# An LSTM on one core: gates f, g and i in PSUM banks of their own, and TensorE's steps without a loop

**Trace summary.** The page is one execution under the profiler, slowest core; times in us unless marked ns, Lnnn a source line. Parts: engine busy times, 40 slices in busy tenths (PEclk is TensorE's granted clock), DMA queues, the critical chain, the costliest instruction groups (busy, mean ns, idle before and its releaser), DMA issues.

```text
span 2000.3 us, 119054 instructions
## 1 busy us (share of the span) xinstructions
PE 1962.6 (98%) x46044; PEld 1854.6 (93%) x46044; DVE 1369.5 (68%) x9747; ACT 617.5 (31%) x4099; POOL 5.1 (0%) x8
## 2 busy tenths in 40 slices
PE   7999999999999999999999999999999999999997
PEld 7999999999999999999999999999999999999986
DVE  5666666666666666666666666666666666666666
ACT  2333333333333333333333333333333333333332
POOL 1000000000000000000000000000000000000000
DMA  2000000000000000000000000000000000000000
GB/s 86 0 0 0 0 0 0 0 0 0 0 0 0 0 0 0 0 0 0 0 21 0 0 0 0 0 0 0 0 0 10 0 0 0 0 0 0 0 10 5
DMA packets 1719, 6.63 MB, mean 3 GB/s; under 512 B 416, under 2 KB 672, under 8 KB 1568
## 3 DMA queue, kind: packets, MB, share of 16 engines
q1 hardware_dynamic: 1696, 6.30, 0.8%
HBM read 4.20 MB, written 2.10 MB: 3 GB/s over the span
## 4 chain that ended last, share of the span: by engine, by line
PE 96%; issue 1%; DVE 1%; ACT 1%; POOLq 0%; DMA 0%; SPq 0%; POOL 0%; DVEq 0%
PE xw_ps L241 24%; PE o_ps L235 16%; PE f_ps L219 13%; PE gi_ps L227 11%; PE gi_ps L219 11%; PE o_ps L211 9%; PE f_ps L227 6%; PE f_ps L200 3%; PE f_ps L197 2%; PE gi_ps L197 1%; PE gi_ps L200 1%; POOLq L43 0%; DMA wh_sb<-w_h 0%; DVE c_ps L450 0%; DVE gi_sum_ps L436 0%
## 5 line engine op out<-in xcount | busy, mean ns | idle before, releaser
L241 PE MATMUL xw_ps<-x_sb,wx_sb 128*128 (+1 forms) x2016 | 618.9, 402 | 11.4 <-DVE wx_sb L338 6.7
L241 PEld LDWEIGHTS xw_ps<-x_sb,wx_sb 128*128 128x128 f32 x2016 | 520.8, 320 | 17.8 <-DVE wx_sb L338 6.7
L317 ACT ACTIVATE tanh_f<-f_sum_ps 128x4 f32<-128x4 f32 x1024 | 177.4, 173 | 1076.6 <-DVE f_sum_ps L431 1076.6
L219 PE MATMUL gi_ps<-h_parts,w_lo 128*128 128x4 f16 x8184 | 469.2, 166 | 0.0
L219 PEld LDWEIGHTS gi_ps<-h_parts,w_lo 128*128 128x128 f16 x8184 | 376.4, 104 | 0.0
L227 PE MATMUL gi_ps<-h_parts,w_hi 128*128 128x8 f16 x8184 | 360.8, 167 | 0.0
L235 PE MATMUL o_ps<-h_parts,w_hi 128*128 128x2 f16 x8184 | 359.8, 165 | 0.0
L211 PE MATMUL o_ps<-xw_sb,ident 128*128 (+1 forms) x3072 | 338.3, 177 | 2.5
L431 DVE TENSOR_REDUCE f_sum_ps<-f_ps 128x4 f32<-128x8 f32 x1024 | 178.6, 174 | 204.2 <-PE f_ps L227 180.6
L227 PEld LDWEIGHTS gi_ps<-h_parts,w_hi 128*128 128x128 f16 x8184 | 297.4, 104 | 0.0
L235 PEld LDWEIGHTS o_ps<-h_parts,w_hi 128*128 128x128 f16 x8184 | 297.4, 104 | 0.0
(11 more groups left out here) (57 smaller groups left out, 2658.4 us busy)
## 6 DMA issues: line engine op xcount, KB each, us to landing
x_sb<-x_p SPq DMA_DIRECT2D x1, 1984.0 KB, 11.1
wx_sb<-w_x SPq DMA_DIRECT2D x1, 1024.0 KB, 4.9
wh_sb<-w_h SPq DMA_DIRECT2D x1, 1024.0 KB, 6.7
out_p<-out_sb SPq DMA_DIRECT2D x1, 1020.0 KB, 4.0
out_p<-out_sb SPq DMA_DIRECT2D x1, 512.0 KB, 2.7
out_p<-out_sb SPq DMA_DIRECT2D x1, 448.0 KB, 2.5
out_p<-out_sb SPq DMA_DIRECT2D x1, 68.0 KB, 1.6
x_sb<-x_p SPq DMA_DIRECT2D x1, 64.0 KB, 4.7
```

Of the source, the lines that this page charges most:

```text
L219: pe.matmul(out, w_tile(w_lo, m, g, k), h_parts[:, k, 0:1].to_broadcast(out.shape), start=False, stop=False, skip_group_check=True)
L241: return pe.matmul(xw_ps[:, chunk * n * B:(chunk + 1) * n * B], w_tile(wx_sb, m, g, k), x_sb[:, ts, k, :], start=(k == 0), stop=(k == KD - 1))
L317: act.activation(tanh_f[:], f_sum, ACT.Tanh, scale=unscale_reg).then_inc(tanh_f_done, 1)
```

**Old kernel.**

| | before |
|---|---|
| median of 3 runs | 1998.55 us (1995.73 to 1999.82) |
| the profiled execution, its own time | 2002.13 us |
| its span | 2000.3 us |
| granted TensorE clock, mean | 1.0 |
| PE busy | 1962.6 us (98%), 46044 matmuls |
| weight loads (PEld) busy | 1854.6 us (93%) |
| DVE busy | 1369.5 us (68%) |
| ACT busy | 617.5 us (31%) |
| instruction fetches by DMA | 0.28 MB and 0.05 MB |
| one step, from one add_f (L431) to the next | 1.91 us |
| idle time of DVE ahead of add_f in an ordinary step | 0.29 us |

**Reference program.**

```python
xW = jnp.einsum('ntd,dg->ntg', x, Wx) + b
c0 = jnp.zeros_like(h0)

def step(carry, xw_t):
    prev_h, prev_c = carry
    a = xw_t + prev_h @ Wh
    i = jax.nn.sigmoid(a[:, :Hdim])
    f = jax.nn.sigmoid(a[:, Hdim:2 * Hdim])
    o = jax.nn.sigmoid(a[:, 2 * Hdim:3 * Hdim])
    g = jnp.tanh(a[:, 3 * Hdim:])
    next_c = f * prev_c + i * g
    next_h = o * jnp.tanh(next_c)
    return ((next_h, next_c), next_h)
_, hs = jax.lax.scan(step, (h0, c0), jnp.swapaxes(xW, 0, 1))
return x + jnp.swapaxes(hs, 0, 1)
```

**Modification.** Gates g and i, which shared a bank in three slots (g, i, g), get banks of their own. The banks of f and g have three columns side by side for each result, one for each bf16 part of the input, so that one identity matmul puts all three in; the sums on VectorE then add three columns. Gate i is built like o: twelve weight matmuls into one column, three identity matmuls for the input, and ScalarE reads PSUM without a sum on VectorE. TensorE's order in a step is f, g, i, o. Some pairs of semaphores that one instruction waited for become one that counts both. The input parts, which had a place for each step of the sequence, lie in a ring of 16 steps, and are cut in halves of 8 steps. All of TensorE's steps are written out, with addresses known when the program is built. The diff, cut to its core:

```diff
-        xw_sb = sb("xw_sb", [P, R, M, SLOTS, U, X_PARTS, B], BF16)
...
+        xw_sb = sb("xw_sb", [P, M, 2, SLOTS, HALF, X_PARTS, B], BF16)
+        xw_whole = sb("xw_whole", [P, R, 2, C, HALF, B])
...
-        f_ps = f_bank[:, 0:M * 2 * B].rearrange("p (m j s b) -> p m j s b", m=M, j=1, s=2)
-        gi_ps = gi_bank[:, 0:M * 3 * 2 * B].rearrange("p (m j s b) -> p m j s b", m=M, j=3, s=2)
-        o_ps = o_bank[:, 0:M * B].rearrange("p (m j b) -> p m j b", m=M, j=1)
+        f_ps, g_ps = (a[:, 0:M * X_PARTS * B].rearrange("p (m s b) -> p m s b", m=M, s=X_PARTS)
+                      for a in (f_bank, g_bank))
+        i_ps, o_ps = (a[:, 0:M * B].rearrange("p (m j b) -> p m j b", m=M, j=1) for a in (i_bank, o_bank))
...
         scan_out = c_bank[:, 0:N * 3]
...
+        scan_g = scan_in[:].rearrange("p n e s -> p n (e s)")[:, :, 1:4:2]
+        scan_i = scan_flat[:, 2::6]
         scan_carry = scan_flat[:, 5::6]
...
-
         @block.tensor
         def _(pe):
-            def put_parts(ps, slots, r, u, start):
-
-                of = xw_sb[:, r, :, slots, u]
-                pe.matmul(ps.rearrange("p m j s b -> p m j (s b)"), ident[:],
-                          of[:, :, :, 0:2].rearrange("p m j s b -> p m j (s b)"),
-                          start=start, stop=False, skip_group_check=True)
-                return pe.matmul(ps[:, :, :, 0], ident[:], of[:, :, :, 2], start=False, stop=not start,
-                                 skip_group_check=True)
-
-            def put_f(r, u, start):
-                return put_parts(f_ps, slice(F, F + 1), r, u, start)
-
-            def put_gi(r, u, start):
-                return put_parts(gi_ps, slice(G, G_AGAIN + 1), r, u, start)
-
-            def put_o(r, u, start):
+            def put_beside(ps, g, u, start):
+
+                return pe.matmul(ps.rearrange("p m s b -> p m (s b)"), ident[:],
+                                 xw_sb[:, :, u // HALF, g, u % HALF].rearrange("p m s b -> p m (s b)"),
+                                 start=start, stop=not start, skip_group_check=True)
+
+            def put_one(ps, g, u, start):
                 for part in range(X_PARTS):
-                    mm = pe.matmul(o_ps, ident[:], xw_sb[:, r, :, O:O + 1, u, part], start=(start and part == 0),
+                    mm = pe.matmul(ps, ident[:], xw_sb[:, :, u // HALF, g:g + 1, u % HALF, part], start=(start and part == 0),
                                    stop=(not start and part == X_PARTS - 1), skip_group_check=True)
                 return mm
...
-            def low_weights(g, halves=range(M)):
+            def low_weights(ps, g):
+                for k in range(M):
+                    for m in range(M):
+                        pe.matmul(ps[:, m, 0], w_tile(w_lo, m, g, k), h_parts[:, k, 0],
+                                  start=False, stop=False, skip_group_check=True)
+
+            def both_parts(ps, g):
+                for k in range(M):
+                    for m in range(M):
+                        mm = pe.matmul(ps[:, m, 0:2].rearrange("p s b -> p (s b)"), w_tile(w_hi, m, g, k),
+                                       h_parts[:, k].rearrange("p s b -> p (s b)"),
+                                       start=False, stop=(k == M - 1), skip_group_check=True)
+                return mm
+
+            def one_part(ps, w, g, part, stop=False, halves=range(M)):
                 for k in halves:
                     for m in range(M):
-                        out = gate_ps(m, g)[:, :, 0]
-                        pe.matmul(out, w_tile(w_lo, m, g, k), h_parts[:, k, 0:1].to_broadcast(out.shape),
-                                  start=False, stop=False, skip_group_check=True)
-
-            def high_weights(g):
-                for k in range(M):
-                    for m in range(M):
-                        out = gate_ps(m, g).rearrange("p j s b -> p j (s b)")
-                        both = h_parts[:, k].rearrange("p s b -> p (s b)")
-                        mm = pe.matmul(out, w_tile(w_hi, m, g, k), both.unsqueeze(1).to_broadcast(out.shape),
-                                       start=False, stop=(k == M - 1), skip_group_check=True)
-                return mm
-
-            def o_weights():
-                for w, part in ((w_lo, 0), (w_hi, 0), (w_hi, 1)):
-                    for k in range(M):
-                        for m in range(M):
-                            mm = pe.matmul(o_ps[:, m, 0], w_tile(w, m, O, k), h_parts[:, k, part],
-                                           start=False, stop=(part == 1 and k == M - 1), skip_group_check=True)
+                        mm = pe.matmul(ps[:, m, 0], w_tile(w, m, g, k), h_parts[:, k, part],
+                                       start=False, stop=(stop and k == M - 1), skip_group_check=True)
                 return mm
...
-                r_next, u_next = r + (u + 1) // U, (u + 1) % U
-                if u == U - 1:
-                    pe.wait_ge(xw_cut, r + 2)
+                u_next = (u + 1) % U
+                if u_next % HALF == 0:
+                    pe.wait_ge(xw_cut, 2 * r + u // HALF + 2)
                 pe.wait_ge(f_sum_done, t + 1)
-                put_f(r_next, u_next, True)
+                put_beside(f_ps, F, u_next, True)
                 if inputs:
 
                     if u == 0:
-                        pe.wait_ge(xw_whole_done, M * (r + AHEAD))
-                    mm = input_product(u // KD, u % KD, bass.ds((r + AHEAD) * U + LAG, U), U)
+                        pe.wait_ge(xw_whole_done, 2 * M * (r + AHEAD))
+                    mm = input_product(u // KD, u % KD, slice((r + AHEAD) * U + LAG, (r + AHEAD + 1) * U + LAG), U)
                     if u >= U - M:
                         mm.then_inc(xw_done, 1)
-                pe.wait_ge(gi_sum_done, t + 1)
-                put_gi(r_next, u_next, True)
+                pe.wait_ge(g_sum_done, t + 1)
+                put_beside(g_ps, G, u_next, True)
+                pe.wait_ge(cell_in_done, 2 * (t + 1))
+                put_one(i_ps, I, u_next, True)
                 pe.wait_ge(tanh_o_done, t + 1)
-                put_o(r_next, u_next, True)
+                put_one(o_ps, O, u_next, True)
                 pe.wait_ge(h_hi_done, t + 1)
-                low_weights(F)
-                low_weights(G)
-                low_weights(I, range(1))
+                low_weights(f_ps, F)
+                low_weights(g_ps, G)
+                one_part(i_ps, w_hi, I, 0, halves=range(1))
                 pe.wait_ge(h_lo_done, t + 1)
-                high_weights(F).then_inc(f_done, 1)
-                low_weights(I, range(1, M))
-                high_weights(G)
-                high_weights(I).then_inc(gi_done, 1)
-                o_weights().then_inc(o_done, 1)
+                both_parts(f_ps, F).then_inc(f_done, 1)
+                both_parts(g_ps, G).then_inc(g_done, 1)
+                one_part(i_ps, w_hi, I, 0, halves=range(1, M))
+                one_part(i_ps, w_lo, I, 0)
+                one_part(i_ps, w_hi, I, 1, True).then_inc(i_done, 1)
+                one_part(o_ps, w_hi, O, 0)
+                one_part(o_ps, w_lo, O, 0)
+                one_part(o_ps, w_hi, O, 1, True).then_inc(o_done, 1)
...
+            put_one(o_ps, O, 0, False).then_inc(o_done, 1)
             pe.wait_ge(w_lo_done, 1)
             pe.wait_ge(x_rest_in, 16)
-            with pe.Fori(0, R - AHEAD) as r:
-                for u in range(U):
-                    step(r, u, True)
-            for t in range((R - AHEAD) * U, T - 1):
-                step(t // U, t % U, False)
+            for t in range(T - 1):
+                step(t // U, t % U, t < (R - AHEAD) * U)
 
         @block.scalar
...
                 act.activation(tanh_f[:], f_sum, ACT.Tanh, scale=unscale_reg).then_inc(tanh_f_done, 1)
-                act.wait_ge(gi_sum_done, t + 1)
-                act.activation(scan_gig.rearrange("p (m b) e -> p m b e", b=B),
-                               gi_sum.rearrange("p m j b -> p m b j"), ACT.Tanh, scale=unscale_reg)\
-                   .then_inc(tanh_gi_done, 1)
+                act.wait_ge(g_sum_done, t + 1)
+                act.activation(scan_g, g_sum[:].unsqueeze(2).to_broadcast(scan_g.shape), ACT.Tanh, scale=unscale_reg)\
+                   .then_inc(tanh_g_done, 1)
+                act.wait_ge(i_done, t + 1)
+                act.activation(scan_i, i_ps.rearrange("p m j b -> p (m j b)"), ACT.Tanh, scale=unscale_reg)\
+                   .then_inc(cell_in_done, 1)
                 act.wait_ge(o_done, t + 1)
                 act.activation(tanh_o[:], o_ps[:, :, 0], ACT.Tanh, scale=unscale_reg).then_inc(tanh_o_done, 1)
...
-            def input_whole(ps, m):
+            def input_whole(ps, r, m):
                 half = slice(m * 4, m * 4 + 4)
-                dve.scalar_tensor_tensor(out=xw_whole[:, half].rearrange("p c u b -> p c (u b)"), in0=ps[:, half],
-                                         scalar=scale_a[:, 0:1],
```

(139 more changed lines are left out.)

**After the run.** Run time went down by 1.2%.

The changed kernel takes 1972.88 us (median of 4 runs, 1972.65 to 1974.72), the kernel before 1997.24 us beside it: a ratio of 0.9879, with a 95% interval of 0.9862 to 0.9896. That is 24 us faster, a quarter of what was forecast.

The account below looks back on a forecast made before the run. The prediction took a ring of dependent work, not a full TensorE, to bound the step. Its terms were 1998 - 87 - 14 + 5, about 1902 us; it predicted 1904 us, range 1880 to 1950.

Parts of the forecast that it names:

- The scan would start 0.09 us earlier: Inside a step: without i's sum and handover (some 0.23 us), the scan starts near 1002.13, about 0.09 us earlier.
- That gain would reach the end of each step: In 1023 steps: the gain, capped by the unchanged way through f, is 0.085 us each, 87 us.
- Leaving TensorE's loop would bring 14 us: At 61 loop returns: VectorE waits 0.52 us for f against 0.29 ordinarily; most of 0.23 us goes, 14 us in all.
- VectorE's edges and side work: On VectorE: its loop edges and its side work, now nearer to the path, may give back 5 us.
- TensorE keeps up with five matmuls more per step: On TensorE: fixed addresses should pay for i's three puts; TensorE is ready some 0.05 us before h.
- The other side: TensorE, through puts at loop pace or instruction fetch, limits at about 2.0 us a step, 2075 us; chance of slower 0.09.

**Why the prediction was wrong.**

The forecast was 1904 us with a range of 1880 to 1950; 1972.88 us lies above it. The direction was right, the size was not. The main cause: the gate o became the last operand of the new h to arrive. In the changed kernel the new h starts 1.68 us after the first weight load of a step, in the kernel before 1.70, although the scan (VectorE's instruction that makes the new cell) starts 0.10 us earlier. With the gate o made from another tanh that lies there early, and nothing else touched, the kernel took 1908.77 us, 67 us less when each is compared with the kernel before beside it. Its output is then no LSTM's, but all matmuls, tanhs and sums are still done.

- **The scan would start 0.09 us earlier, since i loses its sum on VectorE.** Right: it starts at 1.19 us in place of 1.29.
- **That gain would reach the end of each step: 0.085 us, 87 us in all.** This is the step that failed. The prediction followed two ways to the scan, through f and through g and i, and took the scan for the place where the ways meet. It gave the way through o no term, and that way meets theirs later, at the product of the gate o with the tanh of the cell. In the kernel before, o's tanh started 1.16 us after the first weight load and the gate was done at 1.55, 0.11 us earlier than it had to be, counting 0.04 us for the handover to a product at 1.70. Four more weight matmuls for i now stand ahead of o in TensorE's order, 0.027 us each; o's tanh starts at 1.26, 0.10 us later, and its room is spent. A step fell by 0.02 us, 21 us in 1023 steps, and the other 0.065 us were held back by o.
- **Leaving TensorE's loop would bring 14 us.** Its price was right: with TensorE's steps written out alone, in the kernel before, the time fell by 15 us, from 2000.85 to 1985.74, and the excess at a group's edge (where 16 steps end and the loops return) from 0.28 us to 0.05. In the changed kernel the edge still costs 0.23 us, so about 3 us came of it, because VectorE's own loop now delays the sum of f there. The prediction gave VectorE's edges and side work 5 us; the edge costs 0.23 us at each of 61 groups, 14 us. With VectorE's loop written out too, the edge went away and the kernel took 1958.69 us. VectorE's loop was there before as well. But with TensorE's steps written out alone, the sum of f was some 0.08 us late at the edge, which cost 0.05; in the changed kernel it is 0.30 us late. What made it grow is open: the change also made the last piece of input work ahead of the return two instructions, with addresses that follow the loop, where it was one with a fixed address, and no run parts this from the return itself.
- **TensorE keeps up with five matmuls more per step.** Right. The three puts of o (identity matmuls that bring its input into PSUM) take 0.22 us, where they took 0.33 in the loop, and with the gate o off the path the same matmuls fitted into a step of 1.82 us, just in time, where the prediction had estimated 0.05 us to spare. Neither 98% busy nor the chain of waits, which gives TensorE 89%, means that it sets the pace here. The Trainium skill, "Perfetto Trace Analysis", section "Identifying the Most-Contended Engine", says that the busy share of matmuls is no good measure of how close TensorE is to its limit, and points to the share of peak FLOPs and the busy share of weight loads instead. The traces agree as to room: matmuls were 98% busy in the changed kernel and weight loads 94%, and with the gate o off the path the same weight loads were 97% busy in a time 3.4% shorter. But a share of 94% did not mean that TensorE set the pace.
- **The other side: fetching instructions for 1024 steps slows TensorE to 2.0 us a step.** It did not come about: 6.55 MB were fetched, and steps of 1.89 us follow one another evenly within a group.

The sum adds up: 21 us from the steps and 0.05 us at 61 edges, 3 us, make the 24 us measured. The steps are read to 0.01 us, which is 10 us in 1023 of them, so this shows the size of the parts and no more. Of the 96 us that the terms of the forecast add up to, some 66 were held by the gate o and some 6 by the edges.

**What to carry to other kernels.**

In a ring of dependent steps, shortening one way gains only until the next way to each meeting point; so list every operand of every instruction on the ring, with its arrival time and its room, before pricing a change, and charge each reordering on an in-order engine to whatever stands behind it. What a loop's return costs hangs on its delay and on the engine's room, and a change can move both: some 0.08 us of delay cost 0.05 us at an edge here, and 0.30 us cost 0.23. So price the edges of every engine's loop anew. A trace in which a wait vanishes without a shorter step is a sign that another operand now arrives last.

**What the runs showed of the hardware.**

- Written out, without a loop and with fixed addresses, TensorE's same 46044 matmuls of the kernel before showed 1808.2 us busy in place of 1962.6. Three puts of o went from 0.33 us to 0.22. No run parts the loop from the addresses.
- Fetching 6.55 MB of instructions over the changed kernel's run, 3.3 GB/s, was not seen to hold a step up: steps of 1.89 us follow one another evenly within a group.
- At the edge of VectorE's loop the sum of f was 0.30 us late in the changed kernel, which cost 0.23 us, and some 0.08 us late in the kernel before with TensorE's steps written out, which cost 0.05. The Trainium skill, "Advanced Engine Details and Errata", section "Control Flow Timing", gives about 51 ns for a plain branch and 108 ns for one with a compare. The 0.30 us are larger. They may hold register work beside the branch, and no run here parts the two.
